# Writing the routing's normalised rows and scaled transposes on ScalarE in the first attention of a hybrid layer kernel

## The chip, the core and the metric

The kernel runs on one core of a Trainium2 chip, as one program written by hand for five engines: TensorE (PE), VectorE (DVE), ScalarE (ACT), GpSimd (POOL) and SyncE (SP), which hand work to each other through semaphores. The metric is the device time of one execution in microseconds.

## The reference

Four sequences of 1024 tokens, 128 wide (`x`, 4x1024x128, float32), pass four stages, each with a residual: a linear attention with 16 heads of 8, decays and a gate ("first attention"); a feed-forward stage with 8 experts; a softmax attention; the same feed-forward stage again. The feed-forward stage gets `_layernorm(x)` and normalises it once more itself:

```python
xn = (x - mu) * jax.lax.rsqrt(var + EPS) * ln_g + ln_b
abel = jax.nn.gelu(xn @ abel_w + abel_b, approximate=False)
logits = xn @ gate_w_moe + gate_b_moe
tw, ti = jax.lax.top_k(logits, K)          # K = 2 of 8 experts
...
moe = jnp.einsum('besd,bse->bsd', eo, wdense)
...
return residual + abel * (1.0 - g) + nonabel * g
```

`abel`, the expert choice and the rows that go to the experts come from the normalised rows. The kernel computes them ahead of the feed-forward stage, inside the attention. That is "the routing".

## The kernel before

**Tiles and steps.** The 4096 tokens are 32 tiles of 128 (`NT`), eight to a sequence. The first attention is a pipeline of 32 steps `T` (one tile each) behind four lead-in steps. Four steps make a part (`n, k = divmod(T, 4)`). In each step TensorE makes the scores of tile T+1 (L772, four banks), VectorE multiplies them by a decay mask (L688, four times 128x512) and keeps the state (`a_state`, L696, L704), and TensorE makes the values of tile T (L791). Beside that the step has a list of jobs, written out by `a_jobs(T)` (L395): `k`, `q`, `v0`, `v1`, `g` (projections of the next part), `cen`, `var`, `b`, `a` (normalisation, gate and output of the part before), `ex` (steps of a matrix exponential), `rot` and `fold` (products with it).

**Order.** All engines run through the same list in program order. Each job of TensorE goes to one of three banks in turn (`a_bank`, L435), and may start when the job three places before has been read (L800). A job is read by ScalarE if its kind stands in `BY_SCALAR` (L431), else by VectorE; each reader counts its reads with a semaphore of its own (`a_sread`, `a_vread`). In TensorE's queue the scores of the next step stand behind all jobs of this one.

**The routing.** The tiles are routed in units: 8, 8, 4, 4, 4, 4 (`ROUTES`, L276; units 0 to 5). `A_ROUTE` (L377) puts the parts of a unit on steps: unit 0 has its statistics in step 12, roots (POOL, L922), `normalise` and `fx` in step 13, `fa` in 14, `choose` in 15, `fc` in 16, scatters in 17 to 19; unit 1 all this eight steps later (21 for `normalise`), unit 2 in step 25, unit 3 in step 28. Unit 4 is normalised in the drain behind the last step, unit 5 too, but its jobs belong to the feed-forward stage. `route_normalise` (L957) makes, on VectorE, `MR` and the first row of `RR` (scale and offset of the residual), and then one `tensor_scalar` for each tile (L969) that writes the normalised row to a buffer `XNR`. Job `fx` transposes four tiles at a time (L983), and `route_read` (L998) scales the transposes by `ln_g` and `ln_b` and writes them to `XTR`. Job `fa` (L986) multiplies them by the weights, `choose` finds the two experts (VectorE, 16 small instructions), `fc` (L990, L991) counts ranks, `route_weights` (L1064) waits for a `tanh` of ScalarE (L1062) and writes the weights into the row, and `scatter` (L927) sends it to DRAM with two indirect DMAs a tile.

**ScalarE.** `attn_a_scalar` (L528) reads its jobs in the order of the list, and after the last step the `cen` of the last part and the `tanh` of unit 4. Then `Ffn.scalar` (L1192) takes, for each unit in turn, a gelu (L1201, which has the table load in front) and eight or four Identity rows for the residual (L1203); the `tanh` of unit 5 is in front of its own gelu. VectorE's `route_weights` of unit 5 waits for that one, and POOL's last scatters and the first expert tiles wait for the weights.

Of the kernel before, what the change touches and what calls it, by code (L numbers as in the profile page):

```python
# [8 lines left out]
ALU = mybir.AluOpType  # L9
# [6 lines left out]
P = 128  # L16
# [9 lines left out]
GROUP = 4  # L26
# [92 lines left out]
def build(nc, I, out):  # L119
    SL = [float(x) for x in alibi_slopes()]  # L120
    ctx = ExitStack()
    with ctx:
        def sem(name):
            return ctx.enter_context(nc.semaphore(name))

        def sb(name, shape, dt=F32, scope=ctx):
            return scope.enter_context(nc.sbuf_tensor(name, shape, dt))
# [41 lines left out]
        VAR = sb("VAR", [P, 2, TPB])  # L169
        RR = sb("RR", [P, 2, NT])  # L170
        MR = sb("MR", [P, NT])
        MEAN = sb("MEAN", [P, NT])
        half32 = sb("half32", [P, 2, TPB])
        RT = sb("RT", [P, 5, TPB, EXPERTS])
# [34 lines left out]


        norm_row = sem("norm_row")
        norm_turned = sem("norm_rows_turned")
        norm_max = sem("norm_maxima_ready")
        norm_all = sem("norm_all")
# [213 lines left out]
        DRAIN = [("cen", LAST), ("var", LAST), ("b", LAST), ("fx", 4, 0), ("a", LAST), ("fa", 4, 0), ("fa", 4, 1), ("fc", 4, 0)]  # L428
        A_ORDER = [j for T in range(FIRST_STEP, LAST_STEP) for j in a_jobs(T)] + DRAIN
        A_JOB = {j: at for at, j in enumerate(A_ORDER)}  # L430
        BY_SCALAR = ("xt", "k", "q", "v0", "v1", "g", "cen", "rot", "fold", "b2")  # L431
        A_SREAD = {j: at for at, j in enumerate(j for j in A_ORDER if j[0] in BY_SCALAR)}
        A_VREAD = {j: at for at, j in enumerate(j for j in A_ORDER if j[0] not in BY_SCALAR)}

        def a_bank(j):  # L435
            return bank[5 + A_JOB[j] % 3]

        def a_done(e, *j):

            e.wait_ge(a_job, A_JOB[j] + 1)  # L440
# [87 lines left out]
        def attn_a_scalar(e):  # L528
            e.wait_ge(ones_set, 1)
            e.activation(warm[:, :], ones[:, 0:1], ACT.Silu)  # L530
            e.wait_ge(a_zero, 1)
            e.wait_ge(a_tables, 16 * N_TABLES)
            for T in range(FIRST_STEP, LAST_STEP):
                n, k = divmod(T, GROUP)
                if k == 0 and n >= 1:
                    a_copy_o(e, n - 1)
                for g in a_route(T - 1, "choose"):
                    route_tanh(e, g)
                for j in a_jobs(T):
                    if j in A_SREAD:  # L540
                        a_scalar_read(e, j)
            a_copy_o(e, LAST)
            a_scalar_read(e, ("cen", LAST))
            route_tanh(e, 4)

        def a_copy_o(e, n):
            e.wait_ge(a_pv, GROUP * (n + 1))
# [2 lines left out]
            e.activation(OT[:, :], bank[4], ACT.Copy).then_inc(a_ot, 1)  # L550

        def a_scalar_read(e, j):
            kind, n = j
            b = a_bank(j)
            a_done(e, *j)
            if kind == "xt":
                if n >= 2:
                    a_done(e, "g", n - 2)
                e.activation(XTB[:, a_cols(n)], b, ACT.Copy).then_inc(a_sread, 1)
            elif kind == "k":  # L560
                if n >= 2:
                    e.wait_ge(a_score, GROUP * (n - 1))
                e.activation(KT[:, a_cols(n)], b, ACT.Silu).then_inc(a_sread, 1)
            elif kind == "q":
                if n >= 2:
                    e.wait_ge(a_score, GROUP * (n - 1))
                    e.wait_ge(a_pv, GROUP * (n - 1))
                for r in range(R):
                    e.activation(QP[:, r, a_cols(n)], b, ACT.Silu, scale=rmask[:, r:r + 1])
                e.activation(QL[:, a_cols(n)], b, ACT.Silu).then_inc(a_sread, 1)  # L570
            elif kind in ("v0", "v1"):
                if n >= 2:
                    e.wait_ge(a_pv, GROUP * (n - 1))
                at = GROUP * (n % 2) + 2 * (kind == "v1")
                both = b.rearrange("p (c x n) -> p c x n", c=2, x=2)
                e.activation(KN[:, at:at + 2, :], both[:, :, 0, :], ACT.Silu)
                for c in range(2):
                    ins = e.activation(VP[:, at + c, :].rearrange("p (h w) -> p h w", w=VW)[:, :, 0:D],
                                       both[:, c, 1, :].rearrange("p (h d) -> p h d", d=D), ACT.Silu)
                ins.then_inc(a_sread, 1)  # L580
            elif kind == "g":
                if n >= 1:
                    e.wait_ge(a_gate, n)
                e.activation(GT[:, :], b, ACT.Tanh, scale=0.5).then_inc(a_sread, 1)
            elif kind == "cen":
                if n >= 1:
                    e.wait_ge(a_gated, n)
                    a_done(e, "var", n - 1)
                e.activation(OD[:, :], b, ACT.Copy)
                e.activation(OS[:, :], b, ACT.Square).then_inc(a_sread, 1)  # L590
            elif kind == "rot":
                e.activation((rot12, rot)[n][:, :], b[:, 0:P], ACT.Copy).then_inc(a_sread, 1)
            elif kind == "fold":
                if n >= 2:
                    e.wait_ge(w2_folded[n % 2], 16 * (n // 2))
                e.activation(w2s[:, n % 2, :, :].rearrange("p c n -> p (c n)"), b, ACT.Copy).then_inc(a_sread, 1)
            else:
                e.activation(b2r[:, :], b[0:EXPERTS, 0:P], ACT.Copy).then_inc(a_sread, 1)
# [3 lines left out]
        def attn_a_vector(e):  # L602
            e.wait_ge(gens_loaded, 16 * 5)
            e.tensor_reduce(norm[:, :], A[:, :, :], AX.X, ALU.add, apply_absolute_value=True).then_inc(norm_row, 1)
            a_statistics(e, 0)
            e.wait_ge(norm_turned, 1)
            v_steps.chain(e, e.tensor_reduce(nmax[:, :], bank[1][0:NROT, 0:P], AX.X, ALU.max))
            e.tensor_scalar(ndiag[:, :], ident[0:NROT, 0:NROT], nmax[:, 0:1], None, ALU.mult).then_inc(norm_max, 1)
            e.wait_ge(gate_w_done, 1)
            e.tensor_copy(Wnat[:, 2 * P:3 * P], bank[0][:, 0:P]).then_inc(gate_w_copied, 1)  # L610
            a_normalise(e, 0)
            expm_vector(e)
            for T in range(FIRST_STEP, LAST_STEP):
                n, k = divmod(T, GROUP)
                if 0 <= T + 1 < CHUNKS:
                    a_masks(e, T + 1)
                if ("kv", T) in A_JOB:
                    a_state(e, T)
                if k == 0 and 1 <= n + 1 < PARTS:
                    a_normalise(e, n + 1)  # L620
                if T == 2 * GROUP:
                    e.wait_ge(tables_loaded, 48)
                    e.wait_ge(w_late, 16 * len(late_loads))
                    v_steps.chain(e, e.tensor_copy(BASE[:, TPB, :], tab[:, T_BASE:T_BASE + EXPERTS]))
                for job in a_jobs(T):
                    if job in A_VREAD and job[0] not in ("kv",) + ROUTE_KINDS_A:
                        a_vector_read(e, job)
                for g in a_route(T, "statistics"):
                    route_statistics(e, g)
                    route_variances(e, g)  # L630
                for g in a_route(T, "normalise"):
                    for half in range(size_of(g) // GROUP):
                        route_normalise(e, g, half)
                for job in a_jobs(T):
                    if job in A_VREAD and job[0] in ROUTE_KINDS_A:
                        a_vector_read(e, job)
                if k == GROUP - 1 and n + 2 < PARTS:
                    a_statistics(e, n + 2)
                for g in a_route(T, "choose"):
                    route_choose(e, g)  # L640
                for g in a_route(T, "statistics after"):
                    a_read(e, "a", n - 1)
                    route_statistics(e, g)
                    route_variances(e, g)
            a_vector_read(e, ("var", LAST))
            a_vector_read(e, ("b", LAST))
            route_normalise(e, 4, 0)
            a_vector_read(e, ("fx", 4, 0))
            a_vector_read(e, ("a", LAST))
            a_read(e, "a", LAST)  # L650
            route_statistics(e, 5)
            route_variances(e, 5)
            v_steps.chain(e, e.tensor_scalar(mixh[:, :], mixb[:, :], 0.5, None, ALU.mult))
            e.memset(rstd2[:, :], 0.0).then_inc(begins[0], 1)
            for x in range(2):
                a_vector_read(e, ("fa", 4, x))
            route_choose(e, 4)
            route_normalise(e, 5, 0)
            a_vector_read(e, ("fc", 4, 0))

        def a_statistics(e, n):
# [281 lines left out]
        def route_variances(e, g):  # L943
# [9 lines left out]
            v_steps.add(e.tensor_scalar(VAR[:, 1, 0:n], FMV[:, 0:n, 1], 1.0 + EPS, EPS * EPS, ALU.mult, ALU.add))  # L953
            v_steps.chain(e, e.tensor_copy(MEAN[:, tiles_of(g)], FMV[:, 0:n, 0]))
            e.sem_inc(r_stats, 1)  # L955

        def route_normalise(e, g, half):  # L957
            ts = tiles_of(g)
# [1388 lines left out]
```

## Time and profile before

| | us |
|---|---|
| median of 3 runs | 1370.85 |
| lowest, highest | 1364.78, 1371.83 |
| the profiled execution, its own time | 1368.49 |
| its span, first to last instruction | 1366.6 |
| TensorE busy over the span | 1102.0 (81%) |
| VectorE busy | 786.6 (58%) |
| ScalarE busy | 761.8 (56%) |
| GpSimd busy | 398.8 (29%) |
| TensorE's mean granted clock | 0.916 |

A busy time is the union of an engine's instructions. The granted clock is a share of full speed: 1.00 is 2.4 GHz, 0.50 is 1.2 GHz. In the timeline each row has its start, the time that it covers, the engine, the line of the kernel, the output and inputs, how many instructions it merges, and in brackets the idle time of its engine before it and what ended it. The attention of this change lies from the start to about 282 us, its drain and the preparation of the first expert tiles from there to about 340 us.

### The profile page before, as it was taken

The numbers are of one execution on the slowest core, as the hardware profiler recorded it, in microseconds if no ns is written. First come the engines' busy times: TensorE is split into PE (matmuls) and PEld (weight loads), VectorE is DVE, ScalarE is ACT, GpSimd is POOL, SyncE is SP. The second block draws the span as 40 slices with busy tenths as digits, with TensorE's granted clock in tenths as the row PEclk, the third lists the DMA queues.
The fourth block names the chain that finished last, engine by engine and source line by source line (L and its number), as shares of the span: only waits on it lengthen the run. The fifth ranks groups of instructions, "written<-read, shape, count | busy, mean of one in ns | idle before, by whom it ended". The sixth has DMA issues, their size and how long they took to land. (4 is left out here: it accounts for less than half of the span.)

```text
span 1366.6 us, 26362 instructions
## 1 busy us (share of the span) xinstructions
PE 1102.0 (81%) x8218; PEld 640.3 (47%) x8219; DVE 786.6 (58%) x2391; ACT 761.8 (56%) x1155; POOL 398.8 (29%) x387
## 2 busy tenths in 40 slices
PE   4898887862888983689999999999999863889880
PEld 2566555551777872222333233323333322778770
DVE  3768778765466546764345545554444534556446
ACT  2232222115454540478999888988899882454540
POOL 3223362754244442011001104110400522344431
PEclk9999898875899996799999999999999985999995
DMA  7010000126333335433300321032100134333336
GB/s 237 2 50 1 10 27 4 63 68 224 113 126 129 112 130 152 65 48 109 108 1 1 114 105 36 1 113 104 36 1 1 36 124 136 118 123 122 118 101 196
DMA packets 79051, 114.99 MB, mean 84 GB/s; under 512 B 14672, under 2 KB 53872, under 8 KB 78000
## 3 DMA queue, kind: packets, MB, share of 16 engines
q1 hardware_dynamic: 65888, 89.26, 20.1%
q0 software_dynamic: 9088, 20.00, 4.3%
q10 hardware_dynamic: 3984, 4.55, 1.7%
q8 instruction: 53, 0.87, 0.3%
q14 instruction: 38, 0.31, 0.1%
HBM read 56.39 MB, written 39.08 MB: 70 GB/s over the span
## 5 line engine op out<-in xcount | busy, mean ns | idle before, releaser
L2061 PE MATMUL pairC<-EX,V9b 128*9 128x512 f32 x2048 | 273.7, 607 | 4.5 <-DVEq L1988 2.0
L1189 POOL DMA_INDIRECT placed<-YG,DTI x156 | 152.4, 977 | 229.4 <-DVE YG L1318 197.6
L1734 ACT ACTIVATE EX<-pairA 128x1024 f32<-128x1024 f32 x171 | 179.0, 1047 | 21.2 <-DVE pairA L1947 14.1
L1734 ACT ACTIVATE EX<-pairJ 128x1024 f32<-128x1024 f32 x171 | 178.9, 1046 | 20.9 <-DVE pairJ L1947 14.6
L1734 ACT ACTIVATE EX<-pairB 128x1024 f32<-128x1024 f32 x170 | 177.9, 1046 | 21.7 <-DVE pairB L1947 17.2
L936 POOL DMA_INDIRECT routed<-XNR,DI x128 | 125.8, 982 | 194.5 <-DVE XNR L1072 159.6
L1422 PE MATMUL pairC<-w2r,HT 128*128 x1248 | 154.7, 277 | 3.9 <-issue 3.1
L1422 PEld LDWEIGHTS pairC<-w2r,HT 128*128 128x128 f32 x1248 | 149.3, 192 | 12.8 <-issue 10.2
L1214 ACT ACTIVATE XGT<-pairJ,lnbT,lngT 128x256 f32<-128x256 f32 x78 | 44.0, 564 | 146.0 <-PE pairJ L1405 146.0
L1255 ACT ACTIVATE HT<-pairA,WT 128x256 f32<-128x256 f32 x208 | 85.3, 471 | 60.8 <-PE pairA L1412 60.5
L1412 PE MATMUL pairA<-XGT,WT 128*128 128x256 f32 x416 | 102.7, 391 | 0.0
L1405 PE MATMUL pairJ<-ident,XG 128*128 128x128 f32 x156 | 33.9, 301 | 67.6 <-DMA WT<-W 67.4
L1412 PEld LDWEIGHTS pairA<-XGT,WT 128*128 128x128 f32 x416 | 77.2, 196 | 9.1
L1301 DVE TENSOR_TENSOR DT<-XG,HOT 128x32 f32<-128x32 f32 x78 | 15.1, 193 | 104.8 <-issue 68.2
L1309 DVE TENSOR_TENSOR YT<-pairC,b2all 128x256 f32<-128x256 f32 x78 | 33.1, 425 | 66.2 <-PE pairC L1422 60.8
L2049 PE MATMUL pairJ<-QB,KAb 32*128 32x512 f32 (+3 forms) x256 | 52.7, 407 | 7.8 <-DVE KBb L1895 6.4
L2061 PEld LDWEIGHTS pairC<-EX,V9b 128*9 128x9 f32 x2048 | 30.6, 88 | 60.5 <-issue 38.6
L1405 PEld LDWEIGHTS pairJ<-ident,XG 128*128 128x128 f32 x156 | 17.8, 146 | 85.6 <-issue 49.2
L925 POOL TENSOR_TENSOR RR<-VAR,half 128x8 f32<-128x8 f32 (+1 forms) x11 | 24.6, 2234 | 113.2 <-DVEq L955 113.2
L688 DVE TENSOR_TENSOR PA<-pairJ,maskT 128x512 f32<-128x512 f32 x64 | 41.1, 684 | 25.2 <-PE pairA L772 24.0
L2049 PE MATMUL pairA<-QB,KAb 32*128 32x512 f32 (+3 forms) x258 | 52.7, 403 | 1.5 <-ACT EX L1734 1.4
L2049 PE MATMUL pairB<-QB,KAb 32*128 32x512 f32 (+3 forms) x254 | 51.7, 402 | 1.4 <-ACT EX L1734 1.4
(360 smaller groups left out, 2059.5 us busy)
## 6 DMA issues: line engine op xcount, KB each, us to landing
WT<-W SPq DMA_DIRECT2D x78, 258.0 KB, 2.4
XG<-routed SPq DMA_DIRECT2D x78, 144.0 KB, 2.3
O<-placed SPq DMA_DIRECT2D x6, 1056.0 KB, 10.0
QB<-spreadQ SPq DMA_DIRECT2D x12, 512.0 KB
KAb<-spreadK SPq DMA_DIRECT2D x12, 512.0 KB
spreadQ<-QS SPq DMA_DIRECT2D x9, 512.0 KB, 5.0
spreadK<-QS SPq DMA_DIRECT2D x9, 512.0 KB, 5.1
W<-in_w_dram SPq DMA_DIRECT2D x2, 2048.0 KB, 8.6
```

The lines of the kernel that those rows point to most:

```text
L688: e.tensor_tensor(PA[:, T % 2, s, :], bank[s], maskT[:, R * s:R * s + R, :].rearrange("p h n -> p (h n)"), ALU.mult).then_inc(a_masked, 1)
L936: e.indirect_dma_start(out=routed, out_offset=bass.IndirectOffsetOnAxis(ap=places_of(g)[:, t, x:x + 1], axis=0), in_=rows_of(g)[:, t, :], ...
L1189: e.indirect_dma_start(out=placed, out_offset=bass.IndirectOffsetOnAxis(ap=DTI[:, k, a:a + 1], axis=0), in_=YG[:, k, a, :], in_offset=None ...
L1214: e.activation(XGT[:, k, :], bank[k % 2][:, 0:TILE], ACT.Identity, bias=lnbT[:, 0:1], scale=lngT[:, 0:1]).then_inc(self.xt.sem, 1)
L1255: e.activation(HT[:, k, c, :], pairs[k % 2][:, c * TILE:(c + 1) * TILE], ACT.Gelu, bias=WT1[:, k, DF + c:DF + c + 1]).then_inc(self.hevac. ...
L1309: e.tensor_tensor(YT[:, :, :], bank[6 + k % 2][:, 0:TILE].rearrange("p (a n) -> p a n", n=P), b2all[:, bass.ds(x, 1), :].to_broadcast([P, ...
L1405: last = e.transpose(bank[k % 2][:, a * P:(a + 1) * P], XG[:, k, a, 0:P], ident[:, :])
L1412: e.matmul(pairs[k % 2][:, c * TILE:(c + 1) * TILE], WT1[:, k, c * P:(c + 1) * P], XGT[:, k, :], start=True, stop=True).then_inc(self.hjob ...
L1422: last = e.matmul(y, HT[:, k, c, a * P:(a + 1) * P], w2r[:, bass.ds(x * FC + c, 1), :].rearrange("p a n -> p (a n)"), start=(c == 0), stop ...
L1734: e.activation(EX[:, N % 6, :], pairs3[N % 3][:, :], ACT.Exp).then_inc(b_exp, 1)
L2049: last = e.matmul(pairs3[N % 3][:, 512 * x + a - lo:512 * x + z - lo], m[rows, s, g * P:(g + 1) * P], QB[i % 2][rows, s, a:z], start=True, ...
L2061: last = e.matmul(bank[6 + U % 2][PART * r:PART * r + D + 1, :], VB[:, i % 2, g, R * s + r, :], EX[:, (2 * T + r // 2) % 6, 512 * (r % 2): ...
```

## The change

In the first attention VectorE no longer writes the rows. `route_scale` computes `MR`, the first row of `RR` and a new offset `MB` = -mean * rstd, and signals `r_scaled`. `route_rows`, on ScalarE, waits for this signal (and for the scatters of the buffer's last users) and writes each row with one Identity, scale `RR[:, 1]` and offset `MB`. It stands in front of the unit's first `fx` read in ScalarE's order, behind the reads of the other jobs of the step. The `fx` reads move from VectorE to ScalarE, as an Identity with scale `ln_g` and offset `ln_b`; the first one of a unit also waits for the last `fa` of the unit before. In the drain ScalarE writes the rows of unit 4 and reads its transposes before the `tanh`, and writes the rows of unit 5 behind it. ScalarE waits for the late weights at step 8. The other routes (feed-forward stages, second attention) stay with `route_normalise`.

```diff
-        BY_SCALAR = ("xt", "k", "q", "v0", "v1", "g", "cen", "rot", "fold", "b2")
+        BY_SCALAR = ("xt", "k", "q", "v0", "v1", "g", "cen", "rot", "fold", "b2", "fx")
...
+                if T == 2 * GROUP:
+                    e.wait_ge(w_late, 16 * len(late_loads))
                 for j in a_jobs(T):
+                    if j[0] == "fx" and j[2] == 0:
+                        route_rows(e, j[1])
                     if j in A_SREAD:
                         a_scalar_read(e, j)
             a_copy_o(e, LAST)
             a_scalar_read(e, ("cen", LAST))
+            route_rows(e, 4)
+            a_scalar_read(e, ("fx", 4, 0))
             route_tanh(e, 4)
+            route_rows(e, 5)
...
+            if kind == "fx" and n and j[2] == 0:
+                a_done(e, *[x for x in A_ORDER if x[0:2] == ("fa", n - 1)][-1])
             a_done(e, *j)
-            if kind == "xt":
+            if kind == "fx":
+                e.activation(XTR[:, 512 * j[2]:512 * j[2] + 512], b, ACT.Identity, bias=lnbT[:, 0:1], scale=lngT[:, 0:1]).then_inc(a_sread, 1)
+            elif kind == "xt":
...
                 for g in a_route(T, "normalise"):
-                    for half in range(size_of(g) // GROUP):
-                        route_normalise(e, g, half)
+                    route_scale(e, g)
...
             a_vector_read(e, ("b", LAST))
-            route_normalise(e, 4, 0)
-            a_vector_read(e, ("fx", 4, 0))
+            route_scale(e, 4)
             a_vector_read(e, ("a", LAST))
...
             route_choose(e, 4)
-            route_normalise(e, 5, 0)
+            route_scale(e, 5)
             a_vector_read(e, ("fc", 4, 0))
...
+        def route_scale(e, g):
+            ts = tiles_of(g)
+            e.wait_ge(r_rstd, g + 1)
+            pass_wait(e)
+            v_steps.add(e.scalar_tensor_tensor(out=MR[:, ts], in0=MEAN[:, ts], scalar=-1.0, in1=RR[:, 0, ts], op0=ALU.mult, op1=ALU.mult))
+            v_steps.chain(e, e.tensor_scalar(RR[:, 0, ts], RR[:, 0, ts], 1.0, None, ALU.add))
+            e.scalar_tensor_tensor(out=MB[:, ts], in0=MEAN[:, ts], scalar=-1.0, in1=RR[:, 1, ts], op0=ALU.mult, op1=ALU.mult).then_inc(r_scaled, 1)
+
+        def route_rows(e, g):
+            ts = tiles_of(g)
+            e.wait_ge(r_scaled, g + 1)
+            before = r_rows(g, r_buffer(g))
+            if before and not r_offset(g):
+                e.wait_ge(r_scattered[r_buffer(g)], 16 * before)
+            for t in range(size_of(g)):
+                at = ts.start + t
+                ins = e.activation(rows_of(g)[:, t, 0:P], X[:, at, :], ACT.Identity, bias=MB[:, at:at + 1], scale=RR[:, 1, at:at + 1])
+                if t % GROUP == GROUP - 1:
+                    ins.then_inc(r_xn, 1)
```

## Rows read from the trace of the kernel before

**Rows 1.** Busy us by stretch: start:end length, PE PEld DVE ACT POOL, PEclk, DMA, GB/s
```profile
112.00:142.00 30.00, 25.97 (x254) 18.25 (x258) 24.36 (x73) 6.52 (x15) 9.95 (x9) 0.94 0.01 1
...
212.00:282.00 70.00, 55.19 (x522) 37.09 (x515) 56.19 (x197) 14.09 (x32) 37.37 (x37) 0.88 0.13 45
```

**Rows 2.** Timeline of step 13: start us, us, engine line op out<-in xcount [idle before <-releaser]
```profile
126.20 0.15 DVE L962 SCALAR_TENSOR_TENSOR MR<-MEAN,RR 128x8 f32<-128x8 f32 x1
...
126.47 2.14 DVE L969 TENSOR_SCALAR XNR<-X,MEAN,RR 128x128 f32<-128x128 f32 x8
127.18 1.91 PE L826 MATMUL pairC<-Wnat,XTB 128*128 128x256 f32 x4
...
130.39 0.66 PE L983 MATMUL pairC<-ident,XNR 128*128 128x128 f32 x4 [0.61 <-ACT QL L570]
...
130.46 0.48 ACT L578 ACTIVATE VP<-pairC 128x128 f32<-128x128 f32 x2
...
130.98 0.70 PE L772 MATMUL pairJ<-QP,KT 32*128 32x512 f32 x2
...
131.51 0.59 PE L772 MATMUL pairJ<-QP,KT 32*128 32x512 f32 x2
```

**Rows 3.** Groups by line, DVE and ACT, 0 to 520: xcount | busy us, mean ns | idle
```profile
L969 DVE TENSOR_SCALAR XNR<-X,MEAN,RR 128x128 f32<-128x128 f32 x32 | 8.8, 353 | 0.2
...
L998 DVE TENSOR_SCALAR XTR<-pairC,lngT,lnbT 128x512 f32<-128x512 f32 x5 | 4.0, 807 | 3.3 <-PE pairC L983 3.3
...
L569 ACT ACTIVATE QP<-pairC,rmask 128x512 f32<-128x512 f32 x24 | 14.5, 688 | 4.4 <-PE pairC L822 4.4
L1203 ACT ACTIVATE X<-X,MR,RR 128x128 f32<-128x128 f32 x32 | 12.9, 477 | 0.0
...
L530 ACT ACT_TABLE_LOAD x1 | 1.3, 1283 | 16.1 <-issue 16.1
```

**Rows 4.** Timeline of PE, step 16, behind a long wait
```profile
154.27 2.08 PE L829 MATMUL pairB<-OT,cen 128*128 128x512 f32 x2 [4.50 <-DVEq L697]
...
157.91 1.22 PE L772 MATMUL pairJ<-QP,KT 32*128 32x512 f32 x2
...
158.92 1.06 PE L772 MATMUL pairJ<-QP,KT 32*128 32x512 f32 x2
```

**Rows 5.** Busy us by stretch: the same place, the last columns PEclk, DMA, GB/s
```profile
154.00:158.00 4.00, 3.73 (x14) 2.27 (x14) 2.48 (x8) 1.57 (x3) 0.46 (x1) 0.50 0.00 0
```

**Rows 6.** Timeline of step 21
```profile
199.10 1.03 PE L826 MATMUL pairB<-Wnat,XTB 128*128 128x256 f32 x4
...
202.34 0.48 ACT L578 ACTIVATE VP<-pairB 128x128 f32<-128x128 f32 x2
...
202.85 0.70 PE L772 MATMUL pairJ<-QP,KT 32*128 32x512 f32 x2
```

**Rows 7.** Timeline of step 25
```profile
240.46 1.08 PE L983 MATMUL pairC<-ident,XNR 128*128 128x128 f32 x4
...
240.89 0.44 ACT L578 ACTIVATE VP<-pairC 128x128 f32<-128x128 f32 x2
```

**Rows 8.** Timeline of step 28
```profile
267.89 0.60 ACT L596 ACTIVATE w2s<-pairC 128x512 f32<-128x512 f32 x1 [0.34 <-PE pairC L847]
...
269.14 0.63 PE L983 MATMUL pairB<-ident,XNR 128*128 128x128 f32 x4 [1.33 <-DVE XNR L969]
```

**Rows 9.** Timeline of the drain and the start of the first FFN
```profile
299.35 1.91 PE L838 MATMUL pairB<-Woa,OG 128*128 128x128 f32 x8
...
308.86 1.28 ACT L1201 ACT_TABLE_LOAD   x1
...
309.55 0.16 DVE L962 SCALAR_TENSOR_TENSOR MR<-MEAN,RR 128x4 f32<-128x4 f32 x1 [0.18 <-DVE BASE L1040]
...
324.39 0.19 ACT L1062 ACTIVATE TW<-gap 128x4 f32<-128x4 f32 x1
...
324.61 0.19 DVE L1069 TENSOR_TENSOR RT<-RT 128x32 f32<-128x32 f32 x1 [0.19 <-ACT TW L1062]
```

More of the change, by code:

```diff
@@ L171, in build @@
         MR = sb("MR", [P, NT])
+        MB = sb("MB", [P, NT])
         MEAN = sb("MEAN", [P, NT])
@@ L211, in build @@
         norm_row = sem("norm_row")
+        r_scaled = sem("r_rows_scaled")
         norm_turned = sem("norm_rows_turned")
@@ L552, in a_scalar_read @@
         def a_scalar_read(e, j):
-            kind, n = j
+            kind, n = j[0], j[1]
             b = a_bank(j)
+            if kind == "fx" and n and j[2] == 0:
+                a_done(e, *[x for x in A_ORDER if x[0:2] == ("fa", n - 1)][-1])
             a_done(e, *j)
-            if kind == "xt":
+            if kind == "fx":
+                e.activation(XTR[:, 512 * j[2]:512 * j[2] + 512], b, ACT.Identity, bias=lnbT[:, 0:1], scale=lngT[:, 0:1]).then_inc(a_sread, 1)
+            elif kind == "xt":
                 if n >= 2:
```

## The prediction

> **What bounds the kernel now.** I read the busy times by stretch first, then the groups of instructions by line, then the timeline around each place where the change acts. In the first attention (up to about 282 us) neither VectorE nor TensorE is busy throughout: 24.4 and 26.0 of 30 us around the first unit [rows 1]. They hand the step to each other: TensorE waits for VectorE's masks and states in some places, VectorE for TensorE's scores in others. So what counts is who is late in the five places where a unit is normalised: steps 13, 21, 25 and 28, and the drain after step 31. ScalarE is busy 6.5 us of those 30, which makes it look like a free place for work. But it is served in order, and in steps 13, 21 and 25 its reads of the jobs `k`, `q` and `v0` stand ahead of the new work.
>
> In step 13 VectorE begins the eight rows at 126.47 and ends them at 128.6, before TensorE's `v0` products end at 129.09. The second group of transposes (130.39) waits 0.61 us, but for ScalarE's read of `q`, not for the rows, and the scores come straight behind it (130.98) [rows 2]. So in this step VectorE's rows are already hidden behind ScalarE, and TensorE's order sets the pace. The scores stand behind both transposes in TensorE's queue.
>
> **The change, part by part.** *VectorE.* Within the attention a row takes 8.8 us / 32 = 0.275 us there, and a read of the transposes 0.81 us (4.0 / 5) [rows 3]. Removed are 32 rows (8.8 us) and 7 reads (5.7 us); the reads of the last unit stay. Added are six small products for `MB`, each like the neighbour that makes `MR`, which took 0.15 us in step 13 [rows 2]: 1.0 us at 0.16. VectorE is relieved of 13.5 us. That is a gain only where VectorE is what the others wait for.
>
> *ScalarE.* The nearest row for a normalised row is its own Identity over 128x128 with scale and offset from SBUF: 12.9 / 32 = 0.403 us apart, 477 ns for one [rows 3]. Eight take 3.2 us, four take 1.65 us. The read of the transposes has no row of its own. From below a 128x512 read of PSUM with one such operand, 0.69 us [rows 3]; from above one row's 0.477 us plus the 0.69. I take 0.78 us. By the estimate of the Trainium skill, ScalarE: Activation LUTs, section What ACT_TABLE_LOAD costs (186 ns, 0.833 ns an element, 93 ns for each pointer operand) it would be 0.80 us. The read is behind the transposes and nobody waits for it at once in steps 13 to 28 (its products are a step later), so its size is in no term there.
>
> *Step 13.* The last `v0` read ends at 130.94 [rows 2]. Only then do the rows start: first four done at 132.65, all eight at 134.2. The second transposes start at 134.25 instead of 130.39: +3.9 us. Behind them wait the scores of step 15, and VectorE, done with everything at 126.6, has nothing but the masks that need these scores. TensorE now idles from 129.1 to 132.65.
>
> *The clock.* After a wait of 4.50 us the granted clock is 0.50, the lower level of 1.2 GHz [rows 4, 5], and the scores' two matmuls of a bank take 1.22 and 1.06 us, where they take 0.70 and 0.59 at the upper level [rows 4, 2]. So behind the new wait the scores need 2.07 us instead of 1.13, and four transposes 1.08 instead of 0.66 [rows 7, 2]: +1.4 us. Of TensorE the Trainium skill says (TensorE: Matmul & The Clock Gate, Part 1) that throttled is the default state and activity releases it; by that rule a wait costs more than itself, and the trace agrees (0.50 behind the 4.50 us wait). With the clock term the sum below is 18.5 us, without it 13.9. Step 13 with both: +5.3 us.
>
> *Step 21* is the same pattern. ScalarE is free at 202.82, eight rows are ready at 206.05, and the scores, which start at 202.85, directly behind transposes of 0.6 us, slip to 206.7: +3.85 us. TensorE idles 4.4 us from 200.13 [rows 6], so the clock term of 1.4 us again: +5.2 us.
>
> *Step 25* has four rows. ScalarE is free at 241.33, rows ready at 243.0, transposes at 243.08 instead of 240.46: +2.6 us [rows 7]. These transposes already run slow (1.08 us for four). If the clock rises meanwhile I get +2.2 us; if the added wait of 2.6 us keeps it low, the scores behind it take 0.9 us longer: +3.5 us. I take the latter.
>
> *Step 28.* ScalarE has a `fold` read to finish at 268.49. Four rows are ready at 270.18, transposes 1.1 us later than 269.14 [rows 8]. The wait of TensorE grows from 1.3 to 2.4 us. From below +1.1, with the clock +2.5 us; I take +1.1, since the row that shows a fall has twice that wait, 4.50 us [rows 4].
>
> *The drain.* Unit 4's rows end 0.6 us later (1.65 for 1.12 us, and a hand over), and TensorE's last correction job (`a` of part 7) stands behind their transposes [rows 9]. VectorE gets back 1.1 us by not writing unit 5's rows. The important thing is ScalarE: today it loads its table at 308.86, right behind the `tanh` of unit 4, and then works without a gap (gelus and residual rows of units 0 to 4) to the `tanh` of unit 5 at 324.39. VectorE's weights at 324.61 wait for exactly that one, and the last scatters for the weights [rows 9]. The change puts `route_rows` of unit 5 ahead of the table load, and these wait for VectorE's offsets, which follow `MR` (309.55) at about 310.0 (310.6 with the 0.6 us). Rows until 312.25: the table load and the whole chain come 3.4 us later, or 2.8 us without the 0.6. Nothing covers it, since the weights wait only 0.19 us for the `tanh` already and the eight scatters that the expert tiles wait for come behind. So +3.4 us.
>
> *Nothing* for the wait on the late weights in step 8 (they come from ScalarE's own queue and TensorE and VectorE passed the same wait), and nothing for the table: gelu and Identity alternate behind the one load of 308.86 [rows 9]. POOL waits for the same statistics as before. After 340 us the code is the same.
>
> **Sum:** 5.3 + 5.2 + 3.5 + 1.1 + 3.4 = **+18.5 us**. On the profiled execution, 1368.49 us (span 1366.6), 1387.0 us. Its own time is 2.4 us under the median of three, 1370.85; I forecast against the median: **1389.4 us**. The lower ends give 3.9 + 3.85 + 2.2 + 1.1 + 2.8 = 13.9 us (1384.7), the upper ones, with step 28 at 2.5, 19.9 us (1390.8). The runs of before spread by 7 us, which I add in part.
>
> **Rivals.**
> - *The waits come, the clock stays up* and the drain overlaps: 13.9 us, 1384.7 us. For it: in steps 13 and 25 TensorE works before and behind the wait. Against: the slow scores after a 4.50 us wait [rows 4].
> - *VectorE is the bound, ScalarE is free* (ends on the other side): each unit shortens its step by what VectorE lost, in all 13.5 us, 1357.4 us. For it: VectorE is busy 56 of 70 us between 212 and 282, ScalarE 14 [rows 1]. Against: in steps 13 and 21 the row that releases TensorE is ScalarE's. It decides if ScalarE reaches the rows before TensorE reaches the transposes, which would need its `v0` read to end 2 us sooner than its rows show [rows 2, 6].
> - *The first stalls are given back:* VectorE catches up in the steps behind, where TensorE waits for it (4.50 us at 154.27 [rows 4]), so only step 25, 28 and the drain stay: 8.0 us, 1378.9 us. Against: the masks themselves come later, and they are at the head of VectorE's queue; there is no other work it could do first.
> - *All hidden:* TensorE's transposes find other waits in their place and VectorE's 1.1 us in the drain covers the rest, no change: 1371 us. Against: the transposes have only a wait of 0.61 us in front of them in step 13 [rows 2].
> - *A table load around the Identity* in the attention, 1.28 us each, ten or so: another 10 us, 1400 us. Against: Copy, Square, Tanh and Silu share one load there [rows 3], Identity and gelu another [rows 9].
>
> **Chances.** Forecast 0.56, clock up 0.22, given back 0.10, VectorE bound 0.05, all hidden 0.04, table loads 0.03. Differences of under 0.5% (6.9 us) can't be told from none. Slower by more: forecast, clock up, tables and most of given back, 0.88. Within: 0.07. Faster: 0.05. The range reaches from just above the given-back case to 5 us over the upper ends, 1380 to 1396 us; it leaves out VectorE bound, all hidden, table loads and part of given back, some 0.2.
>
> **What would show it.** Right: the transposes L983 wait for ScalarE's rows near 129 and in step 21; VectorE's masks wait over 4 us for scores in steps 14 and 22; clock 0.5 behind them; the table load of L1201 comes 1.5 us or more behind unit 4's `tanh`, and the `tanh` of unit 5 holds VectorE for about 3 us; the stretch from 340 us on has its old length. Wrong: rows of ScalarE much under 0.4 us apart, transposes that start where they did, scores at full speed, or VectorE's idle time gone instead of grown.

## The result and the profile after

| | before | changed |
|---|---|---|
| median of 4 runs | 1371.11 us | 1389.89 us |
| lowest, highest | 1364.78, 1371.83 | 1382.12, 1398.32 |
| the profiled execution | 1368.49 | 1391.82 |
| its span | 1366.6 | 1390.0 |

The changed kernel is slower, by a ratio of 1.015 (95% interval 1.0108 to 1.0193), 18.8 us between the medians. The two profiled executions lie 23.3 us apart, since that of before is 2.6 us under its median and that of the change 1.9 us over its own.

The most useful ruler is the start of VectorE's masks of each step, read from both timelines. They start 0.25 us later in the changed kernel from tile 2 to 14; that is taken off below.

| stretch | delay that it adds | forecast |
|---|---|---|
| step 13: to the masks of tile 15 / of tile 17 | 4.5 / 5.5 us | 5.3 |
| step 21: to the masks of tile 23 / 26 | 5.1 / 6.0 | 5.2 |
| step 25: to tile 27 / 29 | 2.5 / 2.75 | 3.5 |
| step 28: to tile 30 / 31 | 3.4 / 3.6 | 1.1 |
| up to the masks of tile 31 (280.04, now 298.12) | 17.8 | 15.1 |
| from there to the first load of an expert tile (340.32, now 362.31) | 3.9 | 3.4 |
| the rest, 1026.3 us, now 1027.7 | 1.4 | 0 |

Step 13 of the changed kernel, timeline rows as in [rows 2] (L837 is the old L826, L1014 the old L983, L783 the old L772, L699 the masks):

```profile
126.72 0.17 DVE L974 SCALAR_TENSOR_TENSOR MB<-MEAN,RR 128x8 f32<-128x8 f32 x1
126.88 1.03 PE L837 MATMUL pairC<-Wnat,XTB 128*128 128x256 f32 x4
...
130.12 0.48 ACT L591 ACTIVATE VP<-pairC 128x128 f32<-128x128 f32 x2
130.44 3.21 ACT L984 ACTIVATE XNR<-X,MB,RR 128x128 f32<-128x128 f32 x8
...
132.26 1.09 PE L1014 MATMUL pairB<-ident,XNR 128*128 128x128 f32 x4 [4.36 <-ACT XNR L984]
...
133.78 1.09 PE L1014 MATMUL pairC<-ident,XNR 128*128 128x128 f32 x4 [0.43 <-ACT XNR L984]
...
134.80 1.23 PE L783 MATMUL pairJ<-QP,KT 32*128 32x512 f32 x2
...
135.82 1.06 PE L783 MATMUL pairJ<-QP,KT 32*128 32x512 f32 x2
...
136.96 1.29 DVE L699 TENSOR_TENSOR PA<-pairJ,maskT 128x512 f32<-128x512 f32 x2 [10.08 <-PE pairA L783]
```

VectorE has the offsets ready at 126.9. ScalarE comes to the rows at 130.44, behind the reads of `q` and `v0`. TensorE waits 4.36 us, makes the first transposes, waits again, makes the second ones, and only then the scores. VectorE sat idle for 10.08 us in front of its masks (that row ends with it in the brackets). The clock in this place, in the columns of [rows 1], the third from last is PEclk:

```profile
132.00:136.00 4.00, 3.30 (x16) 1.95 (x16) 0.00 (x0) 3.09 (x7) 0.00 (x0) 0.51 0.00 0
```

It is at its lower level, 1.2 GHz: the scores take 1.23 and 1.06 us instead of 0.70 and 0.59 [rows 2]. The stretch of [rows 1] shows what became of the relief:

```profile
112.00:142.00 30.00, 21.78 (x192) 14.25 (x189) 17.61 (x56) 10.54 (x24) 7.96 (x7) 0.89 0.00 1
```

VectorE is busy 17.6 of 30 us where it was 24.4, TensorE 21.8 where it was 26.0. Of VectorE's 6.8 us less, 3.6 are the relief of this unit (2.14 us of rows and two reads of 0.81, less 0.17 for `MB`). The rest, and what TensorE lost (192 matmuls in the stretch for 254), is work that the delay pushed out of these 30 us. The relief is real, but VectorE spends it waiting for the scores. What the new work costs on ScalarE, groups by line as in [rows 3]:

```profile
L984 ACT ACTIVATE XNR<-X,MB,RR 128x128 f32<-128x128 f32 x32 | 13.0, 507 | 6.5 <-DVE MB L974 6.5
...
L568 ACT ACTIVATE XTR<-pairC,lnbT,lngT 128x512 f32<-128x512 f32 x5 | 3.9, 783 | 3.9 <-PE pairC L1014 3.9
```

A row takes 13.0 / 32 = 0.406 us (forecast 0.403), a read 0.78 us (forecast 0.78; the estimate by the Trainium skill, ScalarE: Activation LUTs, section What ACT_TABLE_LOAD costs, was 0.80, so the trace agrees within 3%). Steps 21 and 25, timeline, against [rows 6] and [rows 7]:

```profile
208.04 0.48 ACT L591 ACTIVATE VP<-pairB 128x128 f32<-128x128 f32 x2
...
210.19 0.69 PE L1014 MATMUL pairC<-ident,XNR 128*128 128x128 f32 x4 [4.36 <-ACT XNR L984]
...
212.72 1.22 PE L783 MATMUL pairJ<-QP,KT 32*128 32x512 f32 x2
...
214.88 1.29 DVE L699 TENSOR_TENSOR PA<-pairJ,maskT 128x512 f32<-128x512 f32 x2 [9.26 <-PE pairA L783]
```

```profile
238.59 1.98 PE L826 MATMUL pairC<-Wnat,XTB 128*128 128x256 f32 x4 [2.62 <-DVEq L697]
```

```profile
250.34 1.13 PE L837 MATMUL pairC<-Wnat,XTB 128*128 128x256 f32 x4 [2.62 <-DVEq L708]
...
251.79 0.44 ACT L591 ACTIVATE VP<-pairC 128x128 f32<-128x128 f32 x2
...
253.89 1.09 PE L1014 MATMUL pairC<-ident,XNR 128*128 128x128 f32 x4 [2.42 <-ACT XNR L984]
...
257.49 1.29 DVE L699 TENSOR_TENSOR PA<-pairJ,maskT 128x512 f32<-128x512 f32 x2 [6.39 <-PE pairA L783]
```

The first group is step 21; the single row is step 25 of the kernel before, and the last group step 25 of the changed one. The wait of 4.36 us comes again in step 21, with slow scores behind it. Step 25 adds a wait of 2.42 us. Step 28, the first row from the kernel before, the others from the changed one, against [rows 8]:

```profile
269.69 0.70 PE L772 MATMUL pairJ<-QP,KT 32*128 32x512 f32 x2
```

```profile
283.37 0.60 ACT L609 ACTIVATE w2s<-pairC 128x512 f32<-128x512 f32 x1 [1.31 <-DMA w2f<-w2s]
...
283.86 1.64 ACT L984 ACTIVATE XNR<-X,MB,RR 128x128 f32<-128x128 f32 x4
...
285.64 1.04 PE L1014 MATMUL pairB<-ident,XNR 128*128 128x128 f32 x4 [3.33 <-ACT XNR L984]
...
286.62 1.23 PE L783 MATMUL pairJ<-QP,KT 32*128 32x512 f32 x2
```

The third `fold` read (L609) starts at 283.37, and waits 1.31 us for a DMA: `w2s` has two buffers, and the third fold reuses the first one's, whose read (280.63) was itself 1.0 us late. Set beside before with the delay so far of 14.5 us, this read is 1.0 us late, the rows (0.5 us behind it, 1.6 us long) make it 2.0 us for the transposes, and behind the wait of 3.33 us the scores take 1.23 us at the lower clock, where behind 1.33 us they took 0.70. The drain, against [rows 9] (L1232 is the old L1201, L1093 the `tanh`, L1100 the first of the weights, the last row is the first load of an expert tile):

```profile
316.42 1.65 ACT L984 ACTIVATE XNR<-X,MB,RR 128x128 f32<-128x128 f32 x4 [5.31 <-DVE MB L974]
...
329.76 1.65 ACT L984 ACTIVATE XNR<-X,MB,RR 128x128 f32<-128x128 f32 x4 [1.18 <-DVE MB L974]
...
331.43 1.28 ACT L1232 ACT_TABLE_LOAD   x1
...
346.96 0.19 ACT L1093 ACTIVATE TW<-gap 128x4 f32<-128x4 f32 x1
...
347.18 0.19 DVE L1100 TENSOR_TENSOR RT<-RT 128x32 f32<-128x32 f32 x1 [3.95 <-ACT TW L1093]
...
362.31 0.42 SPq L1170 DMA_DIRECT2D XG<-routed  x1
```

The rows of unit 5 stand between the `tanh` of unit 4 and the table load. From the load to unit 5's `tanh` it is 15.5 us, as before. VectorE now waits 3.95 us for this `tanh`, where it waited 0.19.

### The profile page after: what moved, and what is told of

Read it like the earlier page. It is cut to its first block and busy times, and to the rows that moved or that the text cites. A ratio compares the mean times of both kernels' runs of the same rounds, so it can differ in the third digit from the quotient of the medians.

```text
span 1390.0 us, 26373 instructions
## 1 busy us (share of the span) xinstructions
PE 1110.5 (80%) x8218; PEld 644.7 (46%) x8219; DVE 773.2 (56%) x2358; ACT 779.0 (56%) x1194; POOL 398.7 (29%) x387
## 5 line engine op out<-in xcount | busy, mean ns | idle before, releaser
L1765 ACT ACTIVATE EX<-pairA 128x1024 f32<-128x1024 f32 x171 | 179.0, 1047 | 21.5 <-DVE pairA L1978 14.5
L1286 ACT ACTIVATE HT<-pairA,WT 128x256 f32<-128x256 f32 x208 | 85.3, 471 | 60.6 <-PE pairA L1443 60.3
L1332 DVE TENSOR_TENSOR DT<-XG,HOT 128x32 f32<-128x32 f32 x78 | 15.1, 194 | 106.0 <-issue 69.2
L699 DVE TENSOR_TENSOR PA<-pairJ,maskT 128x512 f32<-128x512 f32 x64 | 41.1, 683 | 54.5 <-PE pairA L783 53.6
L1436 PEld LDWEIGHTS pairJ<-ident,XG 128*128 128x128 f32 x156 | 17.8, 146 | 88.0 <-issue 51.8
L2092 PEld LDWEIGHTS pairC<-EX,V9b 128*9 128x9 f32 x2048 | 30.6, 88 | 60.3 <-issue 39.1
```

The source lines that it names most:

```text
L699: e.tensor_tensor(PA[:, T % 2, s, :], bank[s], maskT[:, R * s:R * s + R, :].rearrange("p h n -> p (h n)"), ALU.mult).then_inc(a_masked, 1)
L1286: e.activation(HT[:, k, c, :], pairs[k % 2][:, c * TILE:(c + 1) * TILE], ACT.Gelu, bias=WT1[:, k, DF + c:DF + c + 1]).then_inc(self.hevac. ...
L1436: last = e.transpose(bank[k % 2][:, a * P:(a + 1) * P], XG[:, k, a, 0:P], ident[:, :])
L1765: e.activation(EX[:, N % 6, :], pairs3[N % 3][:, :], ACT.Exp).then_inc(b_exp, 1)
L2092: last = e.matmul(bank[6 + U % 2][PART * r:PART * r + D + 1, :], VB[:, i % 2, g, R * s + r, :], EX[:, (2 * T + r // 2) % 6, 512 * (r % 2): ...
```

## The experiments

Each is the changed kernel with one edit, if not said otherwise; the edits are shortened. "Masks of tile 31" is the ruler of above. The start of a run can differ by some us ahead of the first routing, so delays are counted from the masks of tile 14, before which no edit acts. Several comparisons rest on one trace of each kernel, and the same code can differ by 1.65 us a place between traces (below): differences of that size show nothing by themselves.

### Rows alone, reads alone

```diff
# rows_only: the reads of fx stay on VectorE, unit 4's too
-        BY_SCALAR = (..., "fold", "b2", "fx")
+        BY_SCALAR = (..., "fold", "b2")
# reads_only: VectorE writes the rows, those of units 4 and 5 too
-                    route_scale(e, g)
+                    for half in range(size_of(g) // GROUP):
+                        route_normalise(e, g, half)
```

> Only the rows are written by ScalarE; VectorE keeps the reads of the transposes. Theory (the rows stand behind ScalarE's reads of k, q and v0, TensorE's scores stand behind the transposes): the masks of the last step start some 18 us later than in the kernel before (280.04 us), as with the whole change (298.12), and the time is within 3 us of the whole change, +17 to +23 us over before. Rival (the reads' place matters as much as the rows'): only about half of it, +8 to +12 us.

> Only the reads of the transposes go to ScalarE; VectorE writes the rows as before. Theory: nobody waits for these reads at once, so the masks of the last step start within 1 us of the kernel before (280.04) and the time is within 0.3% of it. Rival (VectorE is the bound, its relief is worth something): 7 reads of 0.81 us less on VectorE, up to 5.7 us faster. Second rival (any work added on ScalarE stalls TensorE): several us slower.

Rows alone: 1390.48 us, ratio 1.015 (1.0116 to 1.0184), the masks of tile 31 18.6 us behind before. The kernel before had a median of 1369.17 us in this group of runs. Reads alone: 1371.82 us, ratio 1.0007 (0.9983 to 1.0031), 0.6 us behind (0.6 to 1.0 us ahead from tile 15 to 18, then behind, by a loss that other traces show in the same place, below). The whole slowdown belongs to the rows; the reads neither cost nor give anything that can be measured. Step 13 with the rows alone:

```profile
130.37 1.08 PE L1014 MATMUL pairB<-ident,XNR 128*128 128x128 f32 x4 [3.64 <-ACT XNR L984]
...
135.06 1.29 DVE L699 TENSOR_TENSOR PA<-pairJ,maskT 128x512 f32<-128x512 f32 x2 [1.24 <-PE pairA L783]
```

The reads' 5.7 us less on VectorE are not gained: the interval ends at 0.9983, 2.3 us. So the rival in which VectorE is the bound falls. It is only half a surprise: in this kernel the transposes' products come a step later.

### The clock: TensorE kept busy in the wait

```diff
+                if kind == "fx" and j[2] == 0 and n < NEXT - 2:
+                    for _ in range(24 if size_of(n) == TPB else 12):
+                        e.transpose(b[:, 0:P], ident[:, :], ident[:, :])
                 route_tensor(e, n, (kind, j[2]), b).then_inc(a_job, 1)
```

The added transposes write to the bank that the job is about to fill. The long form has 36 and 20 of them.

> The whole change, with 24 (units of 8 tiles) or 12 (units of 4) extra transposes of the identity into the same bank in front of TensorE's wait for the rows. The wait stays, TensorE is busy in it. Theory with the clock: the granted clock behind the wait is 1.0, the delay of the next masks falls from 4.5 to about 3.9 us in step 13, from 5.1 to 3.9 in step 21, 3.4 to 2.2 in step 28, and the later slow work goes too: the last step's masks start near 293 us instead of 298.1. Rival (the clock is not part of it): within 1 us of 298.1.

> As the run named filler, with 36 and 20 extra transposes, so that less than 0.6 us of each wait stays idle. In filler the clock stayed up in step 13 but was at the lower level behind the wait of step 21 (delay of the next masks 5.1 us, as with the whole change). Theory: the fall there is from what was left of the idle time; now the delay in step 21 is 3.7 to 4.1 us, and the last step's masks start 1 to 2 us nearer to before than in filler (13.1 us behind before, both counted from step 14). Rival (step 21's 5.1 us has another cause): still 5.1 us.

| delay of the next masks | step 13 | 21 | 25 | 28 | masks of tile 31 |
|---|---|---|---|---|---|
| changed kernel | 4.5 | 5.1 | 2.5 | 3.4 | 17.8 |
| filler | 3.1 | 5.1 | 0.9 | 1.5 | 13.1 |
| long filler | 4.1 | 3.7 | 1.4 | 1.0 | 11.2 |

With more work on TensorE the masks of tile 31 come 4.7 and 6.6 us sooner than in the changed kernel, and sooner than in the other two traces with rows on ScalarE in the same places (18.6 us with the rows alone, 18.3 in unit5_back, below). The times, 1383.4 and 1381.8 us, are one run each, and the changed kernel itself had a run of 1382.12: they agree, but show it less well. In step 13 the short form kept the clock up, with 1.65 us of idle time left in front of the first transposes:

```profile
131.02 0.65 PE L1017 MATMUL pairB<-ident,XNR 128*128 128x128 f32 x4 [1.65 <-ACT XNR L987]
...
133.19 0.70 PE L783 MATMUL pairJ<-QP,KT 32*128 32x512 f32 x2
```

In step 21, with the same 1.65 us left, it did not, against what was expected. TensorE's rows there and two stretches:

```profile
203.77 2.78 PE L817 MATMUL pairC<-ident 128*128 128x128 f32 x24
...
208.20 0.66 PE L1017 MATMUL pairC<-ident,XNR 128*128 128x128 f32 x4 [1.65 <-ACT XNR L987]
...
209.81 1.09 PE L1017 MATMUL pairC<-ident,XNR 128*128 128x128 f32 x4 [0.95 <-ACT XNR L987]
```

```profile
206.50:208.20 1.70, 0.06 (x1) 0.00 (x0) 0.00 (x0) 1.70 (x6) 0.86 (x1) 1.00 0.00 0
...
209.80:213.00 3.20, 3.19 (x13) 1.37 (x13) 0.01 (x1) 1.32 (x2) 0.00 (x0) 0.50 0.00 0
```

The extra transposes end at 206.55, 1.65 us stay idle, and the second transposes and the scores run at 0.50. With the long form only 0.33 us are left:

```profile
202.75 3.98 PE L817 MATMUL pairC<-ident 128*128 128x128 f32 x35
207.07 0.66 PE L1017 MATMUL pairC<-ident,XNR 128*128 128x128 f32 x4 [0.33 <-ACT XNR L987]
208.68 0.63 PE L1017 MATMUL pairC<-ident,XNR 128*128 128x128 f32 x4 [0.95 <-ACT XNR L987]
```

```profile
208.00:210.00 2.00, 1.32 (x12) 0.73 (x12) 0.00 (x0) 1.86 (x4) 0.00 (x0) 1.00 0.00 0
```

Now it is 1.00, and step 21 costs 3.7 us, as the lengths alone say (3.85). The rival, another cause for the 5.1 us, falls. The 4.1 us of the long form in step 13 say little: its `q` products ran slow ahead of the wait (2.08 us for two, 1.12 in the short form), where no edit acts. In step 28 the short form has the same DMA wait as the changed kernel, but scores at the upper clock:

```profile
279.10 0.60 ACT L609 ACTIVATE w2s<-pairC 128x512 f32<-128x512 f32 x1 [0.89 <-DMA w2f<-w2s]
...
281.87 0.70 PE L783 MATMUL pairJ<-QP,KT 32*128 32x512 f32 x2
```

So of the 3.4 us there, 1.9 are the clock (3.4 to 1.5). In the long form this read does not wait for the DMA either, and 1.0 us is left; the 0.5 between them I put down to the late fold.

In both fillers 1.65 us more are lost between the masks of tiles 18 and 19, where no edit acts: TensorE's granted clock was low there (0.66 and 0.77 over 168 to 173 us), in the changed kernel it was 1.00 over 172 to 175. The same loss, in the same place, stands in the traces of reads_only and later_drain_back, so it is not the filler's. Without it the delay is 11.4 and 9.5 us. So the lower clock behind the waits is worth 6.6 us as the long form reads, and up to 8.3 with this taken off, of the 17.8 us. That is more than the 4.1 of my clock terms (1.4 + 1.4 + 1.3), for the slow work went on into the values behind the masks (1.81 us at 215.90, before 1.08) and into step 28.

### Unit 5's rows back on VectorE

```diff
-            route_rows(e, 5)
...
-            route_scale(e, 5)
+            route_normalise(e, 5, 0)
```

> The whole change, but unit 5's rows are written by VectorE again, so that ScalarE loads its table right behind unit 4's tanh. Theory (ScalarE's chain of gelus sets the drain): from the last step's masks to the first load of an expert tile 61.0 to 61.8 us, where the whole change has 64.19 and before 60.28; up to the masks nothing changes (298.1 within 0.5). Rival (the drain grew through TensorE's lower clock and unit 4's rows alone): 64 us stay.

1385.94 us, one run. From the masks of tile 31 to the first expert tile 61.4 us; changed kernel 64.2, before 60.3. ScalarE's part of the timeline:

```profile
326.30 0.21 ACT L1092 ACTIVATE TW<-gap 128x4 f32<-128x4 f32 x1 [8.21 <-DVE gap L1063]
326.53 1.28 ACT L1231 ACT_TABLE_LOAD   x1
...
342.06 0.19 ACT L1092 ACTIVATE TW<-gap 128x4 f32<-128x4 f32 x1
```

The table load is right behind unit 4's `tanh` again. So 2.8 of the drain's 3.9 us are the four rows in front of ScalarE's chain. What stays is 1.1 us. Counted from the masks of tile 31, unit 4's `tanh` comes 1.7 us later than before (30.25 for 28.60). Of that 0.9 is there when unit 4's statistics start, ahead of its rows, behind `fold` products that take 3.58 us for 2.91; 0.8 comes with the rows. Some 0.6 of the 1.7 is lost again before the first expert tile; what takes it up was not looked for.

### The transposes one step later

```diff
-  ... ("normalise", 13), ("fx", 13), ("fa", 14), ("choose", 15), ("fc", 16)
+  ... ("normalise", 13), ("fx", 14), ("fa", 15), ("choose", 15), ("fc", 16)
-  ... ("normalise", 25), ("fx", 25), ("fa", 26), ("choose", 26), ("fc", 27), ("scatter0", 28)
+  ... ("normalise", 25), ("fx", 26), ("fa", 27), ("choose", 27), ("fc", 28), ("scatter0", 29)
# the scatters of unit 2 one step later too; before_later: the same on the kernel before
-  ... ("normalise", 28), ("fx", 28), ("fa", 29), ("choose", 29), ("fc", 30)
+  ... ("normalise", 28), ("fx", 29), ("fa", 30), ("choose", 30), ("fc", 31)
# later: ScalarE writes the rows behind the step's reads
+                for g in a_route(T, "normalise"):
+                    route_rows(e, g)
```

later_drain_back is later with the rows of units 4 and 5 on VectorE.

> The whole change, but the transposes and products of units 0 to 3 come one step later than the rows (fx in steps 14, 22, 26, 29; fa in 15, 23, 27, 30; choose of units 2 and 3 and all behind it one step later too). ScalarE writes the rows at the end of the step's reads. Theory (only the transposes in the same step make the rows late): the 17.8 us up to the last step are gone, its masks start between 275 and 281 us (before 280.04, whole change 298.12); the drain keeps its 3 to 4 us; the time is within 5 us of before. Rival (rows on ScalarE cost their length wherever they stand): 290 us or later, and 12 us or more over before.

> The kernel before (rows and reads on VectorE) with the same shift by one step. Control for the run named later: if the shift by itself saves time, the masks of the last step start 1 to 4 us before 280.04 and the time is 0 to 0.3% under before; the difference to later, up to the last step, is what VectorE's relief is worth there: theory 0 to 5 us, since VectorE is waited for in some steps only; rival (VectorE is the bound) 11 us.

> As the run named later, but VectorE writes the rows of units 4 and 5, so that ScalarE is not held up in the drain. Theory: up to the last step like later; from its masks to the first expert tile's load within 1 us of the 60.28 of before; the time 3 to 4 us under later, and level with before or up to 5 us under it. Rival (the drain is set by something else): no difference to later.

| | median, ratio (interval) | masks of tile 31 against before, from tile 14 | from there to the first expert tile |
|---|---|---|---|
| later | 1371.70, 1.0019 (0.9997 to 1.0040) | -5.2 us | 68.1 us |
| before_later | 1367.39, 0.9988 (0.9966 to 1.0010) | -4.7 | 65.0 |
| later_drain_back | 1369.23, 0.9986 (0.9965 to 1.0006) | -3.5 | 64.7 |

The same rows on the same ScalarE, and the 17.8 us are gone. The gain ahead of the drain is a little larger than was expected in later and before_later. Of the 1.7 us between later and later_drain_back, 1.6 arise between the masks of tiles 18 and 19, the loss met in the fillers. Step 13 of later:

```profile
122.61 1.13 PE L833 MATMUL pairC<-XTB,Wnat 128*128 128x512 f32 x2 [0.92 <-DVE M L252]
...
124.53 0.70 PE L783 MATMUL pairJ<-QP,KT 32*128 32x512 f32 x2
...
127.12 3.21 ACT L984 ACTIVATE XNR<-X,MB,RR 128x128 f32<-128x128 f32 x8
...
131.35 0.64 PE L1014 MATMUL pairB<-ident,XNR 128*128 128x128 f32 x4
```

The scores go out at 124.53, directly behind `v0`; the rows (127.12 to 130.3) lie beside VectorE's masks, and the transposes at 131.35 find them ready. So what counted was not the length of the rows by itself, but that TensorE's scores stood behind their transposes and had to wait it out. The control says what VectorE's relief is worth in this order: in the traces 5.2 against 4.7 us, 0.5 of 11, which is less than two traces of the same code can differ by. In time later_drain_back and before_later are level too (ratios 0.9986 and 0.9988, ten runs each). The drain of all three is 4 to 8 us longer than the 60.3 of before, which I had not expected in later_drain_back ("within 1 us"): the shift moves unit 3's last job, its weights and scatters into it. That eats the gain. It fits that before_later, with nothing moved to ScalarE, has it too, and the next experiment, which leaves units 2 and 3 in their steps, does not. The drain's own term is there again: 68.1 against 64.7 us with the rows of units 4 and 5 on VectorE. In later it was expected to be 3 to 4 us over before, and is 7.8.

### Only the first two units

```diff
# steps of units 0 and 1 as in later, those of units 2 and 3 as before; reads on ScalarE;
# rows of units 2 to 5 on VectorE
+                    if g < 2:
+                        route_scale(e, g)
+                    else:
+                        for half in range(size_of(g) // GROUP):
+                            route_normalise(e, g, half)
```

> Rows of units 0 and 1 on ScalarE, with fx one step later (14, 22) and fa in 15, 23; all units' reads of transposes on ScalarE; rows of units 2 to 5 on VectorE and their steps as before. Theory: in the run named later units 0 and 1 gained 1.6 us each from step 14 on, unit 2 lost it again and the later jobs of unit 3 made the drain 4 us longer; so here the last step's masks start 2.5 to 4 us before those of before (counted from step 14), the drain is 60 to 61 us, and the time is 0.1 to 0.3% under before. Rival (a relief of VectorE is worth nothing in the end): level, the gain is lost again behind step 24.

1366.56 us against 1368.33, ratio 0.9982 (0.9959 to 1.0005): not told apart from before. The drain is 61.0 us, as expected, but the masks of tile 31 come only 0.3 us ahead of before, not 2.5 to 4. The step that shows it is 13, where this kernel has the code of later and needs 9.61 us from one tile's masks to the next, later 7.96. Its `q` products, which in later took 1.13 us for two, 0.92 us behind the same kind of wait:

```profile
123.17 2.08 PE L836 MATMUL pairC<-XTB,Wnat 128*128 128x512 f32 x2 [0.91 <-DVE M L252]
```

They ran at the lower clock (0.54 over 123 to 125 us; in later 1.00 over 123 to 125). So the 1.6 us a unit that I read from one trace as a gain were partly this. The reference has it too: in step 13 of the kernel before, the two `q` products took 1.72 us and the `v0` products 1.91 (the latter in [rows 2]); in the changed kernel it was 1.13 and 1.03. No version that surely beats before was found.

## Why the prediction was right

The forecast was 1389.4 us, in a range of 1380 to 1396; measured 1389.89. The path was right in all five places; one of the five terms, step 28, had a cost left out, and the total came out this close partly by luck.

- *VectorE's relief* (13.5 us) gives nothing: right, and shown by the reads alone (ratio 1.0007), and for rows and reads together by later_drain_back against before_later (0.9986 and 0.9988).
- *ScalarE's order sets step 13, 21, 25:* right in the mechanism, shown by rows alone and by the shift of one step. The waits of 4.36, 4.36 and 2.42 us stand where they were put, at 3.55, 4.4 and about 2.6 us.
- *Step 13:* 4.5 us to the next masks for 5.3. I took the step of the kernel before as it stood, and did not see that its `v0` products ran slow there (1.91 us [rows 2], now 1.03). With fast ones ScalarE came to the rows 0.6 us sooner than forecast. In rows_only and unit5_back, where `q` and `v0` ran slow again, the delay is 5.5 us.
- *The clock term:* right that it comes. It was mis-sized. I took 1.4 us for steps 13 and 21 each and up to 1.3 in step 25. The fillers put all of it, from step 13 to 31, at 6.6 to 8.3 us. What hangs on the rule of the Trainium skill (TensorE: Matmul & The Clock Gate, Part 1: activity releases the throttled state) is borne out by the trace: with TensorE work that is thrown away in the waits, the masks of tile 31 come 6.6 us sooner (17.8 to 11.2 us of delay).
- *Step 25:* 2.75 for 3.5 us. I let the clock be low in the changed kernel and high before, but the `v0` products of before ran slow already (1.98 us, now 1.13), so part of that loss was there already.
- *Step 28* is the step that failed: 3.6 for 1.1 us. I took the lower of two ends because 2.4 us of wait seemed short. The wait became 3.33 us, since the fold read in front of the rows waits for a DMA that had slipped too, and the clock fell. The short filler, with the same DMA wait and the clock up, gives 1.5 us, the long one, without that DMA wait, 1.0. So the length of 1.1 was right, and what was left out is 1.9 us of clock and some 0.5 of the late fold. The prediction had the clock in its other end, 2.5, and the DMA nowhere.
- *The drain:* 3.9 for 3.4 us. The unit 5 part is 2.8 us, as worked out. What is left is 1.1 for 0.6, and in part it is no cost of the rows but slow `fold` products ahead of them.
- *The other rivals:* the first stalls are not given back, since the 5.5 us of step 13 are whole at the masks of tile 22. There is no table load around the Identity: up to 300 us both traces have one load, at 16 us.
- *Sum:* 18.5 forecast; 18.8 between medians, but 21.7 by the terms in the two traces. The terms were 3.2 us too small, and 1.4 us beyond 340 us had no term. That the medians agree within 0.5 us is luck in part: the runs of the changed kernel spread over 16 us, and the two traces lie 23.3 us apart.

## What to carry to other kernels

An engine's low busy share says nothing of when it comes to new work: ask what stands in front of it in its queue, and what stands behind the consumer in the consumer's queue. If the work is to move to a less busy engine, move its consumer back by a step too (here that took the cost away, and gave no gain), and check that the shift does not push the last unit over the end of the pipeline. Price a new wait of TensorE with the clock that follows it, and look at every chain that the engine starts at the end of a phase, for there four short instructions in front delay all of it.

## What was not expected of the hardware

- Throwing work at TensorE in a wait gives back part of the changed kernel's loss: 24 transposes of 128x128 in float32 for each unit of eight tiles, and 12 for each of four, took the masks of tile 31 from 17.8 to 13.1 us of delay, 36 and 20 of them to 11.2. A rest of 1.65 us idle behind 2.78 us of such work was followed by the lower level in step 21 and by the upper one in step 13 of the same execution; a rest of 0.33 us behind 3.98 us was followed by the upper one.
- The same code with the same wait can go either way: `q` in step 13, behind a wait of 0.9 us, ran at 1.13 us in later and 2.08 us in first_two_later. Over the eleven traces `q` is fast there in five and slow in six, with a wait of 0.9 us in all of them. Between later and first_two_later that costs 1.65 us. A loss of the same size appeared between tiles 18 and 19 of four traces. What decides it in a run stays open; a trace alone can't size an edit of 1 or 2 us in this stage.
